# Graph convolution from high and low halves with counts turned in the relation stage, and third-layer scores as rows with both weights moved together

### What does this kernel compute?

```python
# second layer, after the relation sums gave h1
xw = h1 @ W_gcn
deg = segment_sum(ones, dst) + 1.0
dinv = rsqrt(deg)
out = segment_sum(xw[src] * (dinv[src] * dinv[dst])[:, None], dst)
out = out + xw * (dinv * dinv)[:, None]
# fourth layer
ft = einsum('nhd,od->nho', hv, W)
a1 = sum(ft * attn_l, axis=-1)
a2 = sum(ft * attn_r, axis=-1)
e = leaky_relu(a1[src] + a2[dst], 0.2)
...                       # softmax over the edges of a node, weighted sum of ft[src]
res = einsum('nhd,od->nho', hv, W_res)
out = relu((agg + res).reshape(n, H * DOUT))
```

### Which lines change?

Graph convolution: the counts are turned during the last two relations, between the products. The degrees are summed before the messages. The node's own edge is added to the diagonal of the turned counts for the time of the product. ACT rounds counts and scaled rows to high halves, DVE takes the low halves, and fifteen fp32r matmuls replace six fp32 products in each accumulator. The order is by column halves, over four accumulators in place of two.

Last layer: the attention vectors are multiplied into the weight on DVE during the layer before, the scores come as rows of 24 from TensorE out of the transposed nodes, and are turned into columns afterwards. `W` and `W_res` are moved together, 256 columns to a matmul.

```diff
 # ACT, TensorE: relation stage, last pair of relations
+                                if last and k < NG:
+                                    act.wait_ge(S["ct_tp"], k + 1)
+                                    act.activation(CT[:, k, :], psf[:, 2048:2048 + NP], cp).then_inc(S["ct_cp"], 1)
...
+                def counts_turned(s):
+                    if s == 0:
+                        pe.wait_ge(S["acc_out"], 4)
+                    else:
+                        pe.wait_ge(S["ct_cp"], s)
+                    for g in range(NG):
+                        ins = pe.transpose(psf[:, 2048 + P * g:2048 + P * (g + 1)], C[:, g, P * s:P * (s + 1)], ident[:])
+                    ins.then_inc(S["ct_tp"], 1)
...
+                                if last and k < NG:
+                                    counts_turned(k)
...
             def further():
+                pe.wait_ge(S["ct_cp"], NG)
 # DVE: at the end of further(), ahead of the messages
+                link(dve.tensor_reduce(deg[:], C, AX.X, ALU.add))
+                link(dve.tensor_scalar(deg[:], deg[:], 1.0, None, ALU.add))
+                dve.sem_inc(S["deg_ok"], 1)
...
 # ACT: graph convolution
-            dense(Q_GCN, lambda g, k: R[:, g, k * HALF:(k + 1) * HALF])
+            def counts_hi(s):
+                act.wait_ge(S["deg_ok"], 2)
+                act.activation(cg_hi[:, s, :], CT[:, s, :], cp).then_inc(S["ct_cp"], 1)
+            def gcn_hi(k, g):
+                act.wait_ge(S["steps"], 5 * (Q_GCN + k) + g + 11)
+                act.activation(rg_hi[:, g, k * HALF:(k + 1) * HALF], ps[:, (Q_GCN + k + g) % 2, 0:HALF], cp,
+                               scale=dinv[:, g:g + 1]).then_inc(S["gcn_y"], 1)
...
 # DVE: graph convolution
-            for g in range(NG):
-                dve.tensor_scalar(R[:, g, 0:D], R[:, g, 0:D], dinv[:, g:g + 1], None, ALU.mult).then_inc(S["gcn_y"], 1)
...
+            own_edge(ALU.add)
...
+                    dve.scalar_tensor_tensor(rg_lo[:, g, cols], ps[:, (Q_GCN + k + g) % 2, 0:HALF], dinv[:, g:g + 1],
+                                             rg_hi[:, g, cols].bitcast(F32), ALU.mult, ALU.subtract).then_inc(S["evac"], 1)
+                    if k == 0:
+                        dve.wait_ge(S["ct_cp"], NG + g + 1)
+                        dve.tensor_tensor(cg_lo[:, g, :], CT[:, g, :], cg_hi[:, g, :].bitcast(F32), ALU.subtract).then_inc(S["ct_lo"], 1)
+                    else:
+                        ins = dve.tensor_tensor(x[:, g, :], x[:, g, :], vec[:, 1, :], ALU.add)
...
 # TensorE: graph convolution
-            for s in range(NG):
-                ...
-                for g in range(NG):
-                    ins = pe.transpose(psf[:, 512 * b + P * g:512 * b + P * (g + 1)], C[:, g, P * s:P * (s + 1)], ident[:])
-                ins.then_inc(S["ct_tp"], 1)
...
-            pe.wait_ge(S["gcn_y"], NG)
-            pe.wait_ge(S["ct_cp"], NG)
             for i in range(2 * NG):
-                j, cols = i // 2, slice((i % 2) * HALF, (i % 2 + 1) * HALF)
-                if i >= 2:
-                    pe.wait_ge(S["gcn_ev"], i - 1)
-                acc = ps[:, 2 + i % 2, 0:HALF]
+                c, j = i // NG, i % NG
+                if j == 0:
+                    pe.wait_ge(S["evac"], 5 * (Q_GCN + c + 1) + 2)
+                if i >= GA:
+                    pe.wait_ge(S["gcn_ev"], i - GA + 1)
+                n = 0
                 for s in range(NG):
-                    pe.matmul(acc, CT[:, s, P * j:P * (j + 1)], R[:, s, cols], start=(s == 0), stop=False)
-                pe.matmul(acc, ident[:], R[:, j, cols], start=False, stop=True).then_inc(S["gcn_mm"], 1)
+                    if i == 0:
+                        pe.wait_ge(S["ct_lo"], s + 1)
+                    for l, r in ((cg_hi, rg_hi), (cg_hi, rg_lo), (cg_lo, rg_hi)):
+                        ins = pe.matmul(ps[:, 2 + i % GA, 0:HALF], l[:, s, P * j:P * (j + 1)], r[:, s, c * HALF:(c + 1) * HALF],
+                                        start=(n == 0), stop=(n == 3 * NG - 1))
+                        n += 1
+                ins.then_inc(S["gcn_mm"], 1)
...
 # DVE: last layer (score_weights runs after group 2 of the layer before)
-            scores(2, 10, [(g, 0, H3, S["ft_ev"], g + 1) for g in range(NG)])
+            def score_weights():
+                link(dve.tensor_tensor(bd_sum, bd_hi[:, 0].bitcast(F32), bd_lo[:, 0].bitcast(F32), ALU.add))
+                link(dve.memset(sc_f, 0.0))
+                for k in range(2):
+                    dve.wait_ge(v_in[k], 16 * 6)
+                    link(dve.tensor_tensor(sc_p.rearrange("p (t n) -> p t n", t=KT), bd_sum.unsqueeze(1).to_broadcast([P, KT, P]),
+                                           vec[:, k, :].rearrange("p (t n) -> p t n", t=KT), ALU.mult))
+                    link(dve.tensor_reduce(sc_f[:, H3 * k:H3 * k + 26 * KT].rearrange("p (t n) -> p t n", t=KT)[:, :, 0:2],
+                                           sc_p.rearrange("p (t h c) -> p t h c", t=KT, c=C3), AX.X, ALU.add))
+                link(dve.tensor_copy(sc_hi[:], sc_f))
+                link(dve.tensor_tensor(sc_lo[:], sc_f, sc_hi[:].bitcast(F32), ALU.subtract))
+                dve.sem_inc(A[2]["al_ok"], 1)
...
 # TensorE: last layer
+            def score_rows():
+                pe.wait_ge(A[2]["al_ok"], 1)
+                for b in range(2):
+                    n = 0
+                    for kt in range(KT):
+                        for l, r in ((sc_hi, hT_hi), (sc_lo, hT_hi), (sc_hi, hT_lo)):
+                            ins = pe.matmul(ps[0:2 * H3, 3 + 4 * b, 0:CW], l[:, 2 * H3 * kt:2 * H3 * (kt + 1)], r[:, kt, CW * b:CW * (b + 1)],
+                                            start=(n == 0), stop=(n == 3 * KT - 1))
+                            n += 1
+                ins.then_inc(A[2]["row_tp"], 1)
...
-            for i in range(2 * NG):
-                g, k = i % NG, i // NG
-                if i >= 3:
-                    pe.wait_ge(S["ft_ev"], i - 2)
+            score_rows()
+            for g in range(NG):
+                if g == 1:
+                    score_columns()
+                if g >= 2:
+                    pe.wait_ge(S["ft_ev"], 2 * g - 2)
                 for kt in range(KT):
-                    o = FT_BANK[i % 3] * 512 + P * kt
+                    o = 512 * FT_BANK[g % 2] + 2 * P * kt
                     for m, (l, r) in enumerate(((hT_hi, bd_hi), (hT_hi, bd_lo), (hT_lo, bd_hi))):
-                        ins = pe.matmul(psf[:, o:o + P], l[:, kt, rows_], r[:, k, :], start=(m == 0), stop=(m == 2))
+                        ins = pe.matmul(psf[:, o:o + 2 * P], l[:, kt, rows_], r[:].rearrange("p k n -> p (k n)"), start=(m == 0), stop=(m == 2))
                 ins.then_inc(S["ft_mm"], 1)
```

More of the change, by code:

```diff
@@ L34 @@
 H3, C3 = 12, 64
+SCW = 180
 OUT_HEADS = 8
@@ L44 @@
 NW = NT // TW
+GA = 4
 TB = 4
-CT_DONE = NG
 MB = 4
@@ L70, in gnn_kernel @@
             pass
+        with nc.sbuf_tensor("rg_hi", [P, NG, D], F32R) as rg_hi:
+            pass
         h = sb("h", [P, NG, D])
+        with nc.sbuf_tensor("rg_lo", [P, NG, 780], F32R) as rg_lo:
+            pass
         R = sb("R", [P, NG, 780])
@@ L75, in gnn_kernel @@
                 pass
+        with nc.sbuf_tensor("arena_r", [P, 6528 + GB * D], F32R) as arena_r:
+            pass
         arena = sb("arena", [P, 6528 + GB * D])
+        cg_hi, cg_lo = (arena_r[:, 4608 + NG * NP * i:4608 + NG * NP * (i + 1)].rearrange("p (g n) -> p g n", g=NG) for i in range(2))
         raw = arena[:, 0:4608].rearrange("p (b k n) -> p b k n", b=2, k=KT)
@@ L166, in gnn_kernel @@
         tab = sb("tab", [P, 4, NT])
+        with nc.sbuf_tensor("sc_hi", [P, SCW], F32R) as sc_hi:
+            pass
         gt = sb("gt", [P, 4, NT])
@@ L170, in gnn_kernel @@
         grp = sb("grp", [P, NT // GB], I32)
+        with nc.sbuf_tensor("sc_lo", [P, SCW], F32R) as sc_lo:
+            pass
         ix_f = sb("ix_f", [P, 3, NT])
@@ L208, in gnn_kernel @@
         bd_lo = sb("bd_lo", [P, 2, P], F32R)
+        sc_f = arena[:, 9600:9600 + SCW]
+        bd_sum = arena[:, 9856:9856 + P]
+        sc_p = arena[:, 10000:10000 + D]
         w64 = arena[0:64, 9088:9344].rearrange("p (k n) -> p k n", k=2)
@@ L225, in gnn_kernel @@
             "v_in v_hi v_lo v_mm v_ev "
-            "c_oh c_pe ct_tp ct_cp deg_ok deg_sq gcn_y gcn_mm gcn_ev x_ok ln_c ln_cc ct_ln cl_hi "
+            "c_oh c_pe ct_tp ct_cp ct_lo deg_ok deg_sq gcn_y gcn_mm gcn_ev x_ok ln_c ln_cc ct_ln cl_hi "
             "elu_v elu_m elu_e bd_tp bd_ok ft_mm ft_ev chain").split()}
@@ L239, in gnn_kernel @@
                                            + (" rs1 rd1 o_cp o_tp o_r" if n != 1 else "")).split()} for n in range(3)]
-        FT_BANK = (0, 4, 6)
+        FT_BANK = (4, 0)
         HEADS = ((H2, C2), (1, D), (H3, C3))
@@ L253, in gnn_kernel @@
         S_SKIP = 2 * R1 * (NG - TC)
-        Q_SPLIT = {Q_GCN: Q_G1 + 1, Q_G1: Q_G2, Q_G2: Q_END}
+        Q_SPLIT = {Q_G1: Q_G2, Q_G2: Q_END}
         ST_C1, ST_C2, ST_L1 = 0, 2 * R0, 4 * R0
```

(125 more changed lines are left out.)

### What does the profiler show before the change?

How to read it: one execution, slowest core, us unless ns; L and a number is a source line. 1 busy time by engine, 2 the same in 40 slices (tenths; PEclk the granted TensorE clock), 3 DMA queues, 4 the chain that set the end, 5 groups by cost and what they waited for, 6 DMA issues and landing times.

```text
span 2263.3 us, 34648 instructions
## 1 busy us (share of the span) xinstructions
PE 1970.9 (87%) x11182; PEld 1711.7 (76%) x11183; DVE 1224.8 (54%) x2242; ACT 833.9 (37%) x1117; POOL 549.1 (24%) x538
## 2 busy tenths in 40 slices
PE   6998898989999899689999999976789768767887
PEld 5888886769999877689999999973466746646665
DVE  7831224454435555745555555544453776666775
ACT  2221222322222233234545555542330256322675
POOL 0004756620000266243333331106720000000000
PEclk9999999999999999889999999988989889888899
DMA  5545668735546577467888887758830021110111
GB/s 167 157 148 148 180 182 287 257 103 172 172 157 198 190 259 248 146 206 235 274 265 266 276 268 250 260 173 276 277 114 8 1 72 30 56 33 24 54 47 52
DMA packets 204058, 378.40 MB, mean 167 GB/s; under 512 B 18971, under 2 KB 174412, under 8 KB 203962
## 3 DMA queue, kind: packets, MB, share of 16 engines
q1 hardware_dynamic: 171306, 246.23, 33.8%
q0 software_dynamic: 31216, 128.89, 18.1%
q10 hardware_dynamic: 1440, 1.97, 0.2%
HBM read 288.68 MB, written 88.34 MB: 167 GB/s over the span
## 4 chain that ended last, share of the span: by engine, by line
PE 39%; DVE 7%; issue 5%; DMA 4%; ACT 3%; POOL 1%; ACTq 1%; another core or an unknown queue 0%; DVEq 0%; SPq 0%; POOLq 0%
PE ps L1766 21%; PE ps L1972 4%; PE ps L1937 2%; DMA arena<-in_L_gnn_W_rel 2%; PE ps L1795 2%; PE ps L1648 2%; PE ps L1900 2%; PE ps L2008 1%; ACT arena L806 1%; PE ps L1643 1%; DMA arena<-U,ix 1%; POOL arena L513 1%; DVE arena L1379 1%; PE ps L1568 1%; PE ps L1924 1%
## 5 line engine op out<-in xcount | busy, mean ns | idle before, releaser
L1766 PE MATMUL ps<-w_hi,hT_hi 128*128 128x384 f32 x2052 | 723.6, 353 | 41.9 <-ACT arena L599 13.7
L1766 PE MATMUL ps<-w_hi,hT_lo 128*128 128x384 f32 x2052 | 698.1, 340 | 0.3 <-issue 0.3
L1766 PE MATMUL ps<-w_lo,hT_hi 128*128 128x384 f32 x2052 | 697.8, 340 | 0.1
L1766 PEld LDWEIGHTS ps<-w_hi,hT_hi 128*128 128x128 f32 x2052 | 394.6, 192 | 51.5 <-issue 17.2
L1766 PEld LDWEIGHTS ps<-w_lo,hT_hi 128*128 128x128 f32 x2052 | 394.7, 192 | 0.6 <-issue 0.5
L1766 PEld LDWEIGHTS ps<-w_hi,hT_lo 128*128 128x128 f32 x2052 | 393.6, 192 | 0.0
L513 POOL DMA_INDIRECT arena<-U,ix x252 | 270.1, 1072 | 468.5 <-DMA U<-arena 351.6
L599 ACT ACTIVATE arena<-ps 128x384 f32<-128x384 f32 x160 | 78.1, 491 | 448.2 <-PE ps L1766 388.4
L1648 PE MATMUL ps<-arena,onehot 128*128 128x512 f32 x504 | 195.1, 511 | 16.2 <-DMA arena<-U,ix 6.9
L923 DVE TENSOR_TENSOR w_lo<-arena,w_hi 128x2304 fp32r<-128x2304 f32 x45 | 114.9, 2555 | 115.2 <-ACT w_hi L592 111.2
L549 POOL DMA_INDIRECT h<-h_d,lidx x68 | 85.8, 1262 | 313.0 <-PE ps L1795 267.9
(11 more groups left out here) (260 smaller groups left out, 2993.3 us busy)
## 6 DMA issues: line engine op xcount, KB each, us to landing
arena<-in_L_gnn_W_rel SPq DMA_DIRECT2D x74, 1152.0 KB, 5.9
U<-arena SPq DMA_DIRECT2D x292, 192.0 KB
arena<-in_L_gnn_W SPq DMA_DIRECT2D x36, 1152.0 KB
U<-z SPq DMA_DIRECT2D x28, 864.0 KB
arena<-rows_d SPq DMA_DIRECT2D x42, 320.0 KB, 3.4
arena<-in_L_gnn_root SPq DMA_DIRECT2D x4, 1152.0 KB
arena<-U,ix POOLq DMA_INDIRECT x252
arena<-in_L_gnn_W_root SPq DMA_DIRECT2D x2, 1152.0 KB
```

What stands on the lines that cost most here:

```text
L1766: ins = pe.matmul(acc, l, r[:, j, kt, :], start=(n == 0), stop=(n == 3 * KT - 1))
```

### How long did it take before?

| what | value |
|---|---|
| time, median of 3 runs | 2263.08 us (2256.78 to 2271.3) |
| the profiled execution: own time, span | 2265.1 us, 2263.3 us |
| PE busy | 1970.9 us (87%) |
| PEld busy (weight loads, beside PE) | 1711.7 us (76%) |
| DVE busy | 1224.8 us (54%) |
| ACT busy | 833.9 us (37%) |
| granted TensorE clock, mean | 0.947 of full speed |

### What was expected?

The prediction took a single chain of PE, ACT and DVE work to set the time in both places, with one round trip of rows in the third layer. 2263 - 18 (convolution, net) - 16 (third layer): about 2228 us, 2214 to 2244 eight times in ten.

### What happened to the run time?

The edit saved 1.5% of the run time.

| | before | after |
|---|---|---|
| time, median (4 runs each, side by side) | 2267.19 us (2256.78 to 2273.8) | 2236.56 us (2233.14 to 2244.69) |
| ratio, 95% interval | | 0.9846 (0.9801 to 0.9892) |
| span of the profiled execution | 2263.3 us | 2231.4 us |
| PE, DVE, ACT busy | 1970.9, 1224.8, 833.9 us | 1944.1, 1220.8, 836.4 us |
| granted TensorE clock, mean | 0.947 | 0.95 |

A forecast was written before the change was run, and what follows sets the result against it.

The forecast's parts named there:

- the transposes would start 5 to 6 us sooner: Ahead of the convolution's projection: with counts turned earlier (4.78 us on PE), node-row transposes start some 5 to 6 us sooner.
- PE would go straight from the projection into the convolution: Between projection and convolution: half-column order spares PE the stand of about 4 us while DVE scales all rows.
- fifteen fp32r matmuls of high and low halves: Convolution, ten accumulators: 2.6 us each at 0.173 us a matmul, 26 in place of 38.7, so 12.7 us less.
- the relation stage would pay 3 to 5 us for the turning: Relation stage, PE nearly full: 25 turns of 0.12 to 0.19 us plus copies on ACT cost 3 to 5 us.
- The prediction's net for this move: Early turning of counts: transposes 5 to 6 us sooner, against 3 to 5 us paid in the relation stage.
- the reduction of the degrees costs at most 1 us: Degrees summed ahead of the messages, before the convolution: a cost of at most 1 us.
- the rows of scores would be back 11.7 us after the last layer's first product: Third layer's start: 36 matmuls take 5.2 us, copies 1, return 5 later, near 2074.5 in place of 2091.54.
- the wide matmuls would end before the maxima of two heads: Third layer: 90 wide matmuls, some 10 to 12 us, end before the maxima of two heads do.
- The last layer's term, 16 us: Third layer's start: about 16 us less from early score rows, with wide matmuls ending before two heads' maxima.
- the scores of the weights, some 5 us of DVE, fit where it waits for PE: Weights' scores for the third layer: some 5 us on DVE, placed where DVE waits for PE.
- The rival: Convolution and third layer: low PE clock, 150 matmuls take 52 not 26 us, 2265 us; within 1% had 0.11.

### Why was the prediction right, and where its terms were off?

The main cause: two serial chains became shorter, and no other stage changed by more than the same code does between executions (the stage ahead of the message sums took 747.6 us in the trace before, 738.2 in another kernel with the same code there, and 738.9 after). From the message sums to the layer norm behind the convolution the kernel took 95.6 us before and 71.0 after; from the next layer norm to the first residual sum of the last layer 72.1 and 54.3. That is 24.6 + 17.8 = 42 us by the traces, less 1.1 to 2.9 us that the turning of the counts costs in the relation stage: 39.5 to 41.3. The measured gain was 35 us, twice (ratio 0.9846, interval 0.9801 to 0.9892, and 0.9844, 0.9817 to 0.9872). With the convolution's part alone the kernel gained 13.5 us, with the last layer's alone 21. The prediction had said 2228 us for 2236.56, with a gain of 35; the terms it names add up to 34.

That the gain met the measured one so closely is in part luck. By the traces its terms were some 6 us too small together, and the times hold about as much less than the traces, at a place that no run shows; the intervals (24 to 45, and 29 to 41) hold both sums. The mechanism, two chains that become shorter by known steps, is what the traces show. What the sum left out is the clock in the kernel before. PE stood 2.16 us ahead of the projection and 3.42 ahead of the convolution, and ran the first products of both at a granted clock of 0.52 (1680.5 to 1684.0) and 0.71 (1716.9 to 1722.8); after the change both had 1.00 (1683.3 to 1741.3), though PE had stood 2.08 us ahead of the projection there too. That is worth some 1.5 us in the projection and 2.0 in the convolution, beside the waits themselves.

Step by step, with what the traces give for each:

- That the transposes would start 5 to 6 us sooner once the counts are turned elsewhere: from the adding of the sums to the first projection product it took 15.6 us before and 10.1 after. With the turning put back after the messages it took 15.8, and the way to the layer norm was 7 us longer than with the whole change.
- That PE would go straight from the projection into the convolution, without waiting for DVE to scale all rows, for 4 us: the chain after has 31.70 us of projection and then at once the convolution, 36.4 us from first product to first product before, so 4.7 us. About 1.5 of them are the first ten matmuls of the projection, which came every 0.32 us before and every 0.173 after; the sum had not counted these. No run takes this step back by itself.
- That in the convolution fifteen fp32r matmuls of high and low halves, in place of six plain fp32 products, would take 2.6 us an accumulator, 12.7 less in all: 2.63 was measured. The term was mis-sized, since it counted the accumulators of before at 3.87 us, their pace in the middle; the stage ran 40.7 us from its first product to its last eviction, and 26.3 after, 14.4 less. With plain fp32 products in the new order (five to an accumulator, as the node's own edge now sits in the counts) it took 32.27 us. So the halves pay 6.0 us. The other 8.4 are the sixth product that is gone (ten times 0.645, 6.45) and the first accumulator, which took 5.87 us before in place of 3.87. A plain fp32 product took 0.645 us against 0.173 for an fp32r matmul of as many columns, 3.7 times as long, so three matmuls of halves beat it by 0.645 - 0.52 = 0.125 us only. The Trainium skill, page "FP8 and Floating Point Precision", section "TensorE Precision Notes", says that a true fp32 product makes four passes through the array; the 3.7 times measured here come near it.
- That the relation stage would pay 3 to 5 us for the turning: 2.9 on PE, of which some 1.1 show in the length of the stage, so ACT's copies held up nothing that could be seen. The prediction's net for this move was 0 to 3 us of gain. The traces show 4 to 6, and in the times there is none: with the counts turned late the kernel took 2217.69 us, with the whole change 2219.6.
- That the reduction of the degrees costs at most 1 us: it took 3.48 us of DVE, and from the last relations to the message sums it was 184.7 us after the change and 184.3 before.
- That the rows of scores would be back 11.7 us after the last layer's first product, where they took 28.7: 11.0. The 36 matmuls of 320 columns took 5.45 us, the copies 0.76, the round trip 4.8.
- That the wide matmuls would end before the maxima of two heads: the last eviction ended at 2066.5 and the maxima were turned at 2069.45. The last layer's term, 16 us, was 1.8 too small; the prediction's own times, rows back at 2074.5 in place of 2091.54, already give 17. With the two matrices moved apart the layer's start took 7.1 us longer. The 128-column matmuls come every 0.112 us and the 256-column ones every 0.12 (90 from 2053.7 to 2064.5), so the narrow ones are not set by their columns. The Trainium skill, "TensorE: Matmul & The Clock Gate", section "LDWEIGHTS (loading the stationary operand)", gives a weight load as its columns divided by 1.2 in ns, so 107 ns for 128 columns. The spacing of 0.112 us at full clock lies near it, though a load's own record lasts 0.19 us.
- That the scores of the weights, some 5 us of DVE, fit where it waits for PE: they took 5.2 us, and the evictions of the layer before them took 25.8 us from the first group to the last with and without them.

The rival, that the clock stays low in both stages and nothing is gained, did not come: the clock was 1.00 in the projection and the convolution (1683.3 to 1741.3) and 1.00 at the start of the last layer (2048 to 2066).

What stays open: with the convolution's part alone the time fell by 13.5 us (ratio 0.994, interval 0.9917 to 0.9963), though the trace of that kernel is 22 to 23.5 us shorter in the convolution than the two traces without that part (94.1 and 95.6 to 72.1). Its runs had a lower granted clock on average, 0.945 against 0.950 before. Where the difference is lost was not shown.

### What carries over to other kernels?

When a stage is one chain from engine to engine, price a change by the chain: work moved to where its engine has to wait anyway is nearly free (the 5.2 us of score weights on DVE lengthened nothing), and a faster matmul alone was worth 6 of 24.6 us here. A stand of TensorE can cost more than its length, as the first products behind it may run at the lower clock. Behind a stand of 2.16 us ten matmuls came every 0.32 us in place of 0.173, behind one of 2.08 us after the change none did; so count both ways. Two changes at one place can both be needed: rows that return early pay in full only when the matmuls beside them end early too. Where an untouched stage varies by as much as a part of the change is worth (22 us here), compare the lengths of the touched stages between traces, and use the total time to see whether anything else moved; here it did, by 7 to 9 us with the convolution's part.

### What had not been expected of the hardware

The stretch up to the first message sums, the same program in all eight profiled kernels, took 472.9 to 495.1 us, and 472.9 to 476.6 in the four traces that come from one chip.

The same 25 transposes of counts took 5.61 us between the messages and the projection (417 to 475 ns a record), where PE had stood 4.39 us and the granted clock was 0.51, about the 1.2 GHz level. Between the relations' products they cost 2.9 us (270 to 273 ns a record), where PE had been busy all along and the clock was 1.00, the 2.4 GHz level. Work moved out of a place behind a wait can thus shrink by the clock alone.
